# A two-layer transformer kernel: first layer's output stage by tile, first queries and query weights made there, second attention's first pair loaded during the projection stage

**Trace summary.** The page is one execution under the profiler, slowest core; times in us unless marked ns, Lnnn a source line. Parts: engine busy times, 40 slices in busy tenths (PEclk is TensorE's granted clock), DMA queues, the critical chain, the costliest instruction groups (busy, mean ns, idle before and its releaser), DMA issues. The chain is left out here.

```text
span 1763.2 us, 23187 instructions
## 1 busy us (share of the span) xinstructions
PE 1569.1 (89%) x7008; PEld 1076.6 (61%) x7008; DVE 1019.2 (58%) x2725; ACT 706.3 (40%) x1176; POOL 429.7 (24%) x650
## 2 busy tenths in 40 slices
PE   5998999998998887599948899999998985899898
PEld 4887888886666665377734545555554543646484
DVE  5453666665453344488966776666667754586121
ACT  5533566565542223233313544555554441115110
POOL 0001777775001223022310212212221122130000
PEclk9999999999999998799958999999999997999999
DMA  4002221220001222455578224224404006434200
GB/s 162 1 1 78 99 98 65 98 101 13 24 24 49 78 72 100 111 157 166 172 195 283 47 66 106 51 62 105 98 15 104 10 9 197 156 128 191 85 11 12
DMA packets 101161, 158.73 MB, mean 90 GB/s; under 512 B 12741, under 2 KB 63685, under 8 KB 93513
## 3 DMA queue, kind: packets, MB, share of 16 engines
q1 hardware_dynamic: 96840, 147.87, 27.5%
q0 software_dynamic: 1920, 5.51, 1.1%
q10 hardware_dynamic: 2304, 4.20, 0.6%
HBM read 114.67 MB, written 42.87 MB: 89 GB/s over the span
## 5 line engine op out<-in xcount | busy, mean ns | idle before, releaser
L1758 ACT ACTIVATE l_pt<-banks 128x1024 f32<-128x1024 f32 (+3 forms) x288 | 218.0, 809 | 186.5 <-PE banks L1641 185.8
L1827 DVE CUSTOM_DVE_ANT_0 l_cutoff<-banks,l_edges 128x384 f32<-128x384 f32 (+3 forms) x384 | 202.5, 542 | 119.4 <-issue 116.1
L1678 PE MATMUL banks<-l_pt,l_v 128*64 128x512 f32 (+3 forms) x1152 | 229.7, 521 | 1.3 <-POOL l_pt L1733 1.3
L1621 PE MATMUL banks<-l_k,l_q 96*128 96x384 f32 (+3 forms) x592 | 189.3, 398 | 43.6 <-DMA l_k<-layer_qk 17.3
L1621 PEld LDWEIGHTS banks<-l_k,l_q 96*128 96x128 f32 x592 | 103.2, 199 | 136.0 <-DVE l_mx L1827 43.3
L696 POOL TENSOR_TENSOR ex_hl<-ex_h,ex_hh 128x512 fp32r<-128x512 f32 x128 | 165.2, 1296 | 82.8 <-ACT ex_hh L664 82.4
L1732 POOL TENSOR_TENSOR l_turn<-l_before 128x2 f32<-128x2 f32 x192 | 39.6, 206 | 447.0 <-ACT l_pt L1758 441.0
L730 DVE SCALAR_TENSOR_TENSOR ex_rw<-banks,ex_wb 128x512 f32<-128x512 f32 x128 | 88.5, 691 | 85.9 <-PE banks L75 85.8
L1641 PE MATMUL banks<-l_q,l_k 98*128 98x512 f32 (+3 forms) x576 | 135.5, 358 | 2.9 <-ACT l_pt L1758 1.4
L1678 PEld LDWEIGHTS banks<-l_pt,l_v 128*64 128x64 f32 x1152 | 71.6, 140 | 108.0 <-issue 94.2
L1830 DVE TENSOR_REDUCE l_mx<-banks 128x1 f32<-128x384 f32 (+1 forms) x208 | 113.1, 544 | 39.5 <-PE banks L1621 39.1
(11 more groups left out here) (390 smaller groups left out, 3190.6 us busy)
## 6 DMA issues: line engine op xcount, KB each, us to landing
ex_wb<-gates_by_expert SPq DMA_DIRECT2D x16, 1024.0 KB, 4.8
l_q<-layer_qk SPq DMA_DIRECT2D x21, 512.0 KB, 7.5
l_k<-layer_qk SPq DMA_DIRECT2D x21, 512.0 KB, 13.3
layer_v<-qkv_vs SPq DMA_DIRECT2D x16, 512.0 KB, 4.6
layer_qk<-qkv_yh SPq DMA_DIRECT2D x32, 256.0 KB, 3.0
layer_qk<-qkv_yl SPq DMA_DIRECT2D x32, 256.0 KB, 3.2
l_v<-layer_v SPq DMA_DIRECT2D x8, 1024.0 KB, 16.8
ex_ws<-ew_in SPq DMA_DIRECT2D x16, 384.0 KB, 5.1
```

The source lines that it names most:

```text
L1621: pe.matmul(out, q[0:K3, par, h, qt * P:(qt + 1) * P], k[0:K3, par, h, k0 * P:k1 * P], start=True, stop=True).then_inc(a_mm, 1)
L1678: last = pe.matmul(bank[h * 2 * HD:(h + 1) * 2 * HD, (qa - b * BT) * P:(qz + 1 - b * BT) * P], v[:, par, kt, h, :], pt[:, step_part(b, j), ...
L1758: act.activation(pt[:, step_part(b, j), :, 0:width], G.banks[:, 2 * slot:2 * slot + 2, 0:width], ACT.Exp, scale=scale).then_inc(p_done, 1)
L1827: dve.tensor_tensor_reduce(cutoff[:, n % 4, 0:width], G.ps[5 + n % MB][:, 0:width], masked, 1.0, NEG, ALU.add, ALU.max, mx[:, h, m, c:c + ...
```

**Old kernel.**

- time, median of 3 runs: 1771.3 us (1767.79 to 1775.81)
- profiled execution, its own time: 1764.92 us
- its span: 1763.2 us
- TensorE matmuls busy: 1569.1 us (89%)
- VectorE busy: 1019.2 us (58%)
- ScalarE busy: 706.3 us (40%)
- GpSimd busy: 429.7 us (24%)
- GpSimd product 128x512 in `stage_qkv` (line 1319), mean: 1382 ns
- matmuls 577 to 620 us (output stage), busy: 35.42 of 43.00 us, clock 0.92
- matmuls 702 to 718 us (change of stage), busy: 6.74 of 16.00 us, clock 0.62
- matmuls 850 to 870 us (projection stage), busy: 19.86 of 20.00 us, clock 1.00

**Task.**

```python
x = L0_attn_hidden_states
xn = _layernorm(x)
x = x + L0_attn(xn) + L0_ffn(xn)        # "output stage": the sum of these, then the norm below
# L0_attn: out = attn @ o_w.T + o_b ; L0_ffn: shared + acc @ Wup.T
# shared = (xn @ sw1.T * square(relu(xn @ swg.T))) @ sw2.T
xn = _layernorm(x)
x = x + L1_attn(xn) + L1_ffn(xn)
# L1_attn: q, k, v = split(xn @ w_qkv); q, k = rmsnorm by head, rotary; windowed causal softmax; @ w_out
# L1_ffn:  scores = xn @ w_router; top 256 tokens go through attention and an MLP
```

**Patch.** The output stage goes by tile: statistics, root and norm of each tile follow its output, and its transposition follows the next tile's output. The splits of the attended values are written over the feature columns of their own block, which no one reads any longer; gate buffers and their banks are doubled. In the last block the query weights of the second layer are split, the queries of tiles 0 and 1 are made, and the key weights are loaded. The projection stage starts with these, splits key and value weights by quarters and builds its tables on GpSimd. Queries and keys of the first pair of heads, blocks 0 to 2, are loaded back while it runs; block 3 is loaded by `stage_attend1`.

```diff
+    def __init__(self, G, M, tag, jobs, cols=1024, ring=2, stage=None, first=0, held=0):
+        self.ring, self.first, self.held = ring, first, held
...
+        self.stage = stage or M.sb(tag + "stage", [P, ring, max(p[0].shape[1] for p in self.pieces)])
 
     def at(self, n):
-        return self.stage[:, n % self.ring, 0:self.pieces[n][0].shape[1]]
+        return self.stage[:, (n + self.first) % self.ring, 0:self.pieces[n][0].shape[1]]
...
+            if n >= self.held:
+                act.wait_ge(self.w_in[n % self.ring], 16 * ((n - self.held) // self.ring + 1))
...
+        jobs.append((G.qw[:, 0, :], G.qw[:, 1, :], I["w_qkv"][:, 0:D].rearrange("(c p) n -> p c n", p=P)))
+        weights = SplitWeights(G, M, "o0w_", jobs, cols=D, ring=NC, stage=G.stage)
+        QUERIES = weights.upto[1]
+        PIECES = weights.upto[2]
...
+        hsh, hsl = M.sb("hsh", [P, 2, 2, TB], F32R), M.sb("hsl", [P, 2, 2, TB], F32R)
+        r = [G.kvb[:, :, :].rearrange("p g n -> p (g n)"), M.sb("r", [P, TB])[:, :]]
...
+        def split(b, g):
+
+            cols = slice(b * TB, (b + 1) * TB)
+            return G.xTh[:, g, cols], G.xTl[:, g, cols]
+
+        def gate_bank(n):
+
+            return {0: 0, 1: 2, 2: 6, 3: 0}.get(n, 0 if n % 2 else 2)
+
+        before_bank = {3: 0, 4: 1, 5: 3, 6: 4, 7: 5}
+
+        def score_banks(b):
+
+            return (G.ps[2], G.ps[3]) if b < NB - 1 else (G.ps[4], G.ps[5])
+
+        def halves_at(b, k):
+
+            if b == 0:
+                return [3] if k == 0 else []
+            return [2 * (b + 1) + k] if b + 1 < NB and k < 2 else []
+
+        def pieces_at(b, k):
+
+            return [(QUERIES, QUERIES + 1), (QUERIES + 2,), (QUERIES + 3,), ()][k] if b == NB - 1 else ()
...
+            def key_weights(c):
+
+                n = PIECES + c
+                sp.wait_ge(weights.w_lo, n - NC + 1)
+                sp.dma_start(G.stage[:, n % NC, :], I["w_qkv"][c * P:(c + 1) * P, D:2 * D]).then_inc(k_in, 16)
+
+            load_x(0)
+            load_x(1)
...
+            for t in range(NT):
+                if t >= 1:
+                    store(t - 1)
+                if 1 <= t < NT - 1:
+                    load_x(t + 1)
+                if t == 1:
+                    weights.load(sp, NC, None)
+                if t % BT == BT - 1 and t > BT:
+                    store_scores(t // BT - 1)
+            for c in range(NC):
+                key_weights(c)
+            store(NT - 1)
             store_scores(NB - 1)
+            sp.wait_ge(k_in, 16 * NC)
...
+                    if n in before_bank:
+                        pe.wait_ge(h_done, before_bank[n] if n == 3 else before_bank[n] + 1)
+                    if n == 3:
+                        pe.wait_ge(h_done, 1)
+                    if n == 6:
+                        pe.wait_ge(row_sb, 1)
+                        pe.wait_ge(pair_sb, 1)
...
+            def queries(t):
+
+                pe.wait_ge(lo_ready, t + 1)
+                weights.ready(pe, 2)
+                if t == 0:
+                    pe.wait_ge(h_done, 2 * NB)
+                else:
+                    pe.wait_ge(row_sb, NB - 1)
+                mm3(pe, G.ps[2 * t], [((G.xTh[:, c, t * P:(t + 1) * P], G.xTl[:, c, t * P:(t + 1) * P]),
+                                       (G.qw[:, 0, c * D:(c + 1) * D], G.qw[:, 1, c * D:(c + 1) * D]))
+                                      for c in range(NC)]).then_inc(q_mm, 1)
+
+            for b in range(NB):
                 if b + 1 < NB:
                     shared(b + 1)
                 if b == 0:
                     weights.ready(pe, 1)
-                in_turn(b, output, transposes)
-                if b >= 1:
-                    scores(b - 1)
+                for k in range(BT):
+                    t = b * BT + k
+                    output(t)
+                    if t >= 1:
+                        transposes(t - 1)
+                    if b >= 1 and k == 1:
+                        scores(b - 1)
+                    if b >= 1 and k == 2:
+                        pairs(b - 1)
+            queries(0)
+            transposes(NT - 1)
+            queries(1)
+            scores(NB - 1)
+            pairs(NB - 1)
...
+            def rectified(n):
+
+                act.wait_ge(u_mm, 2 * n + 1)
+                wait(act, hl_done, n - 1)
+                act.activation(r[n % 2], G.ps[gate_bank(n)][:, :], ACT.Relu).then_inc(r_done, 1)
+                act.wait_ge(r_done, n + 1)
+                act.activation(r[n % 2], r[n % 2], ACT.Square).then_inc(t_done, 1)
+
+            def highs(n):
+
+                b, half = n // 2, n % 2
+                act.wait_ge(h_done, n + 1)
+                wait(act, o_mm, (b - 1) * BT)
+                act.activation(hsh[:, b % 2, half, :], r[n % 2], ACT.Copy).then_inc(hh_done, 1)
+
+            def attended(b, groups):
+                act.wait_ge(u_mm, 4 * (b + 1))
+                for g in groups:
+                    act.activation(split(b, g)[0], G.X[:, b * NC + g, :], ACT.Copy).then_inc(ath_done, 1)
...
+            rectified(0)
+            rectified(1)
+            attended(0, (0, 1))
+            highs(0)
+            attended(0, (2, 3))
+            highs(1)
+            rectified(2)
+            weights.high(act, 0, QUERIES)
+            highs(2)
+            for t in range(NT):
+                b, k = t // BT, t % BT
+                if t >= 1:
+                    high(t - 1)
+                normal(t)
+                if b >= 1 and k == 1:
+                    score_row(b - 1)
+                for n in halves_at(b, k):
+                    rectified(n)
+                    highs(n)
+                for n in pieces_at(b, k):
+                    act.wait_ge(u_mm, 4 * NB)
+                    weights.high(act, n, n + 1)
+                if b + 1 < NB and k == 2:
+                    attended(b + 1, range(NC))
+            high(NT - 1)
+            score_row(NB - 1)
...
+            def total(t):
+                dve.wait_ge(o_mm, t + 1)
+                dve.wait_ge(xb_done, t + 1)
+                dve.wait_ge(atl_done, (t // BT + 1) * NC)
+                dve.tensor_tensor(G.X[:, t, :], G.ps[4 + t % 2][:, :], xr[:, t % 2, :], ALU.add).then_inc(x1_done, 1)
+
+            def variance(t):
+                dve.wait_ge(x1_done, t + 1)
+                chain.done(dve.bn_stats(stats[:, :], G.X[:, t, :]))
+                chain.done(dve.bn_aggr(mv[:, :], stats[:, :]))
+                wait(dve, sd_ready, t)
+                dve.tensor_scalar_add(ve[:, :], mv[:, 1:2], LN_EPS).then_inc(var_ready, 1)
+
+            def scales(t):
+                s = slice(t % 2, t % 2 + 1)
+                wait(dve, xn_ready, t - 1)
+                dve.wait_ge(sd_ready, t + 1)
+                chain.done(dve.reciprocal(rstd[:, s], sd[:, :]))
+                dve.scalar_tensor_tensor(shift[:, s], mv[:, 0:1], -1.0, rstd[:, s], ALU.mult, ALU.mult
+                                         ).then_inc(rstd_ready, 1)
...
+            gated(0)
+            gated(1)
+            attended(0, (0, 1))
+            lows(0)
+            attended(0, (2, 3))
+            lows(1)
+            gated(2)
+            weights.low(dve, 0, QUERIES)
+            lows(2)
...
+            for t in range(NT):
+                b, k = t // BT, t % BT
+                total(t)
+                variance(t)
+                if t >= 1:
+                    low(t - 1)
+                scales(t)
+                for n in halves_at(b, k):
+                    gated(n)
+                    lows(n)
+                for n in pieces_at(b, k):
+                    weights.low(dve, n, n + 1)
+                if b + 1 < NB and k == 2:
+                    attended(b + 1, range(NC))
+                if b >= 1 and k == 3:
+                    score_columns(b - 1)
+            low(NT - 1)
...
+            for k, n in ((1, "k"), (2, "v"))], cols=D, ring=NC, stage=G.stage, first=2 + 1 + NC, held=NC)
...
+            def first_pair(b):
+
+                for k in range(2):
+                    sp.wait_ge(qk_out[k], 64 * (2 * b + 2))
+                cols = slice(b * TB, (b + 1) * TB)
+                for dst, which in ((G.q0, 0), (G.k0, 1)):
+                    for n, part in enumerate((0, which, 1 - which)):
+                        sp.dma_start(raw(dst[n * HD:(n + 1) * HD, :, cols]),
+                                     S.qk[which, part, 0:2 * HD, cols].rearrange("(h d) t -> d h t", h=2)
+                                     ).then_inc(first_in, 16)
...
+            weights.load(sp, NC, None)
...
+                if t % BT == 1 and t > BT:
+                    first_pair(t // BT - 1)
...
+            keys(0)
+            keys(1)
+            values(0)
+            transposes(0)
+            for t in range(2, NT):
+                queries(t)
+                keys(t)
+                transposes(t - 1)
+                values(t - 1)
+            values(NT - 1)
...
+            weights.high(act, 0, NC)
+            squares(0, 0)
```

(150 more changed lines are left out.)

175 lines of the change are left out of this document (69 added, 106 removed).

**Outcome.** The kernel now needs 2.4% less time.

The kernel takes 1729.65 us after the change (median of 4 runs, 1728.43 to 1732.1) against 1770.87 us before (4 runs, 1767.79 to 1775.81): a ratio of 0.9762, 95% interval 0.9738 to 0.9785, 41 us less.

A forecast was written before the change was run, and what follows sets the result against it. TensorE was taken as the busiest engine but not kept supplied. Gains of 20 + 12 + 2 + 7 = 41 us on a serial path, with 1 us taken off, gave 1731 us, range 1716 to 1748 us.

The forecast's parts named there:

- 22.5 us of waits behind the splits: Output stage: TensorE's waits of 15.2 us for the shared gate and 7.3 us for attended splits should nearly all go.
- The output stage, forecast at 20 us: From the first attention's end to the last small transposition: the stage's end was put 20 us earlier.
- starts at the low clock: Output stage: some of TensorE's starts at the low clock were to go too, about 3 us.
- handshakes: Output stage: the synchronisation now needed for each tile was to cost a little; no size was given.
- The two query products: Tail of the output stage: 24 matmuls moved there from the projection stage, counted as about 5.5 us.
- The start of the projection stage: From last small to first rotary transposition: 37.4 us estimated to become 25 us, a gain of 12 us.
- one value product moved into the wait ahead of the last rotary transposition: Later tiles of the projection stage: the product fills TensorE's wait there, a gain of 2 us.
- The start of the second attention: The 14.96 us wait for the first keys shrinks to the change of stage, a gain of 7 us.
- The way to the other side: Output stage: a tile's chain outgrows the next product, TensorE waits some 3 us on 16 tiles; about 1782 us; slower: 0.02.

**Why the prediction was right, and where its steps missed.**

The prediction was 1731 us in a range of 1716 to 1748; the kernel takes 1729.65 us.

**Main cause.** The output stage lost 23.1 of its 172.9 us. Before, VectorE and ScalarE worked through the gate and the attended splits of a later block only after the norm of the block before, and TensorE waited for them at three block heads, 14.9 us in all. After the change these splits are made one block ahead between the tiles, and that wait is down to 1.9 us. That this order carries the gain was shown by putting it back while the norm stayed by tile: between two kernels that differ in nothing but the place of the splits and the gate's third pair of banks, which that place needs, the time rose from 1744.4 to 1774.8 us, and the output stage from 166.0 to 191.7 us. That shows the cause and not its size in the kernel before: with the order put back the waits behind splits came to 26.6 us, more than the old ones. With the output stage alone changed the kernel took 1745.2 us, about two thirds of the gain.

**What the forecast had wrong in these waits.** It counted 22.5 us of waits behind the splits and named one cause for all, that a whole block's splits run first. The four waits in the kernel before (timeline of TensorE):

```profile
545.66 0.80 PE L73 MATMUL banks<-xTh,swgh 128*128 128x512 f32 x1 [7.61 <-DVE kvb L1174]
...
583.43 0.80 PE L73 MATMUL banks<-xTh,swgh 128*128 128x512 f32 x1 [6.08 <-DVE kvb L1174]
...
623.97 0.79 PE L73 MATMUL banks<-xTh,swgh 128*128 128x512 f32 x1 [1.52 <-DVE kvb L1174]
...
670.50 0.76 PE L73 MATMUL banks<-wqh,o_ath 128*128 128x512 f32 x1 [7.32 <-DVE o_atl L1178]
```

The last three fit. The first, 7.6 us at the start of the stage, has no norm ahead of it. There VectorE itself stood idle for 4.3 us, because its program asks for the router weights before it makes the gate (timeline of VectorE before):

```profile
543.76 0.24 DVE L1143 CAST o_wrh<-o_wr 128x4 fp32r<-128x4 f32 x2 [4.29 <-DMA o_wr<-w_router_in]
...
544.91 0.69 DVE L1174 TENSOR_TENSOR kvb<-banks,kvb 128x512 f32<-128x512 f32 x1
```

The change also moves the router weights behind the first splits, gives the squares to ScalarE and the gate a third pair of banks. With the first two of these but only two pairs of banks that wait was 3.8 us, and with all three 1.75 us, the change of stage. So it went as forecast, but for another reason, and in that the forecast was lucky. The shares of the router weights and of the squares were not measured apart.

**The output stage, forecast at 20 us, gave 23.1.** Idle time fell from 33.0 to 11.1 us, near the 22.5 us counted. For starts at the low clock the step allowed about 3 us. This term was too small: the granted clock in the stage rose from 0.90 to 0.98, and at the 0.231 us per matmul of before (140.4 us for 609) the 632 matmuls of after would have been busy for 145.7 us and not for 139.1, so it gave 6.6 us. It was offset in part by a new wait that the prediction had only as "handshakes": 4.6 us at the head of the third block, where the bank of the next gate is not free until a copy of scores is made, and that copy stands on VectorE behind four splits and the next tile's norm. The Trainium skill, page "TensorE: Matmul & The Clock Gate", section "Why this matters for your kernels", advises against longer pauses between bursts of matmuls, since the engine goes back to its low clock after them. The trace agrees: after the 4.6 us wait the granted clock was 0.66 from 616 to 622 us, after 1.00 from 592 to 606 us; after the 1.9 us wait it stayed at 1.00 (655 to 691 us).

**The two query products, counted as 5.5 us of extra work, cost almost nothing.** Without them the stage took 149.2 us and with them 149.8, since they stand where TensorE would wait for the last tile's norm and split. The prediction had charged them in full; it was on the safe side here.

**The start of the projection stage, forecast at 12 us, gave 12.2.** From the last small to the first rotary transposition it takes 25.2 us for 37.4. The total was right and its parts less so: the prediction named 9 us of landing, 5.6 us of table products and 7 us of VectorE's first tile, 21.6 of its 25 us. In the trace it was 12.2 us until the tables' factors had landed, with the change of stage in it, 5.4 us of table products on GpSimd, 1.7 us until VectorE had split the value weights, a term that the prediction did not name, and 6.0 us for the first tile.

**The step that missed its sign: one value product moved into the wait ahead of the last rotary transposition, forecast to save 2 us.** The stretch from first to last rotary transposition took 144.6 us for 142.6, so it lost 2. The last wait did shrink from 5.4 to 2.9 us, but a wait of 3.1 us opened ahead of the second transposition, where the same product had stood. The tiles pass VectorE at their own pace of some 9.5 us each, so the product only moved the idle time of TensorE from the end to the start, and there the clock was 0.84 for the next 10.7 us. With the values put back to their old place the stretch took 143.1 us, with full clock and a last wait of 5.6 us. The low clock at the second tile is not due to the product's place alone: with only the output stage changed and the projection stage as of old, the same stretch took 144.2 us. What granted or withheld the clock in that case stays open.

**The start of the second attention, forecast at 7 us, gave 5.7.** Loading the first pair late again put 5.7 us back. In the medians it put 3.6 us back, and there the intervals overlap. TensorE's wait for keys went from 15.0 to 7.8 us, which is the change of stage, as forecast, but VectorE then held TensorE for another 3.8 us, as its first real work came 4.4 us after its first instruction. Up to 2.4 us of that is new: VectorE's small casts share the time with a memset of the changed kernel, on GpSimd (below).

**The way to the other side did not come about.** It assumed that a tile's chain (sum, statistics, root, norm) outgrows the next tile's product. The chain of a tile of the fourth block after the change, on VectorE (start, busy, operation):

```profile
660.32 0.69 DVE L1267 TENSOR_TENSOR tokens<-banks,o_xr 128x512 f32<-128x512 f32 x1 [2.08 <-PE banks L75]
661.05 0.69 DVE L1271 BATCH_NORM_STATS2 o_stats<-tokens 128x6 f32<-128x512 f32 x1
661.78 0.18 DVE L1272 BATCH_NORM_AGGREGATE o_mv<-o_stats 128x2 f32<-128x6 f32 x1
661.99 0.15 DVE L1274 TENSOR_SCALAR o_ve<-o_mv 128x1 f32<-128x1 f32 x1
662.07 0.68 DVE L1287 TENSOR_TENSOR xTl<-banks,xTh 128x512 fp32r<-128x512 f32 x1
662.66 0.15 DVE L1280 RECIPROCAL o_rstd<-o_sd 128x1 f32<-128x1 f32 x1
662.85 0.16 DVE L1281 SCALAR_TENSOR_TENSOR o_shift<-o_mv,o_rstd 128x1 f32<-128x1 f32 x1
```

From 660.32 to 663.01 us it is 2.7 us, the normalisation on ScalarE adds 0.8 us, and a tile's 21 matmuls take 4.8 us. TensorE waited for a normalised tile for 1.7 us in the whole stage.

**The sum.** 23.1 + 12.2 - 2.0 + 5.7 = 39.0 us in the traces, and 41 us in the medians. In a second profile of the kernel before the same stretch took 2.9 us longer than in the first, which covers the difference. That the forecast came within 1.4 us of the time is in part luck: its four terms were off by +3.1, +0.2, -4.0 and -1.3 us, and these partly cancel.

**What to carry to other kernels.**

When a busy engine waits at the head of each block, look at what the engines that feed it do first: here the inputs were there in time, but the work stood behind the norm of the block before, and doing it one block ahead took 14.9 us of waits down to 1.9 and gave clock on top. Look also at what the feeding engine itself waits for: in the longest of the old waits, 7.6 us, VectorE stood idle for 4.3 us on a load of small weights that it did not need yet. A product that is moved into a wait saves only if the engine that ended the wait isn't the one that sets the pace; else the wait appears where the product was. Independent products at the tail of a stage can be nearly free (here 0.6 us for 5.5 us of work), and where buffers or banks are shared out anew, ask of each copy that frees one what it stands behind: three blocks of scores in banks that the next products needed cost 14.7 us.

**What the runs showed of the hardware.**

VectorE slows down beside GpSimd, which the prediction had not reckoned with when it took tables and memsets off VectorE. In the changed kernel, VectorE (timelines of VectorE, start and busy) splits four quarters of the key weights, then four of the value weights while GpSimd makes the tables (702.5 to 707.9 us):

```profile
694.31 2.50 DVE L192 TENSOR_TENSOR qkv_kl<-stage,qkv_kh 128x512 fp32r<-128x512 f32 x4 [3.39 <-ACT qkv_kh L186]
...
705.51 4.10 DVE L192 TENSOR_TENSOR qkv_vl<-stage,qkv_vh 128x512 fp32r<-128x512 f32 x4
```

The same four operations took 4.10 us for 2.50. At the start of the second attention the four small casts took 2.99 us beside GpSimd's memset of 3.51 us:

```profile
869.99 2.99 DVE L1998 CAST l_mrow<-l_edges 128x64 fp32r<-128x64 f32 x4
```

In the kernel that loads the pair late, where GpSimd does not write that memset, they took 0.56 us:

```profile
868.00 0.56 DVE L1989 CAST l_mrow<-l_edges 128x64 fp32r<-128x64 f32 x4
```

So up to 2.4 us of the saving in that stage went to GpSimd's memset; in return VectorE no longer writes the rows of ones that GpSimd now fills, which took it 4.7 us in the kernel that loads the pair late. The operation on VectorE that reads a bank did not slow: the split of a transposed tile (`xTl<-banks`) at 614.66 us took 0.68 us beside a GpSimd addition (613.86 to 615.12 us). The Trainium skill, page "GPSIMD Engine Reference", section "Specifications", says that GpSimd's interfaces to SBUF are shared with VectorE, and that operations of VectorE with two inputs in SBUF, or in a two-port mode, contend with it. The runs agree as to the subtraction of two SBUF tiles, 1.03 us each for 0.62. Making the tables took VectorE 2.5 us (715.4 to 717.9 us) in the kernel with only the output stage changed, and takes GpSimd 5.4 us; no run moved them alone, so what their place costs or gives in all was not measured.

In the output stage more idle time of TensorE went with a lower granted clock. It stood idle for 11.1 us at a clock of 0.98 in the changed kernel, 14.0 us at 0.95 with the output stage alone changed, 20.3 us at 0.94 with the scores in the output banks, 33.0 us at 0.90 in the kernel before, and 41.9 us at 0.89 with the splits at the block's head. In the last of these kernels the matmuls that took 139.1 us in the changed one were busy for 150.3 us, 11.2 us more and a quarter of the stage's 42 us of loss, beside 30.8 us of idle time.
